# Two transformer layers on one core: the experts' weights prepared by one load, cast, subtraction and store each, at other places of GpSimd's program

### What is the reference?

```python
x = x + _L0_attn_ref(_layernorm(x, axis=-1), ...)          # 16 heads of 8
x = x + _L0_xattn_ref(ctx_1024, ctx_1024, _layernorm(x, axis=-1), mask_1x1xSxS2_ik0, ...)
x = x + _L0_ffn_ref(_layernorm(x, axis=-1), ...)
x = x + _L1_attn_ref(...)                                  # 16 query heads, one key and value head
x = x + _L1_xattn_ref(...)
x = x + _L1_ffn_ref(...)
...
h = jax.nn.gelu(jnp.einsum('bsd,edi->bsei', x, ew1) + eb1)  # E = 8 experts, 128 -> 512
all_outputs = jnp.einsum('bsei,eid->bsed', h, ew2) + eb2    # 512 -> 128
...
return x + _mlp(x, sh_w1, sh_b1, sh_w2, sh_b2) + moe_out    # one shared expert
```

### What was edited?

The host lays `w1` and `w2` of an expert side by side, so that one transfer of 512 KB loads both. One cast and one subtraction cover both, and one store of 512 KB writes the four halves. Experts take turns between two staging buffers and two buffers for the halves, so the load of the next is issued ahead of the cast of this one. The second buffers lie in the tile `on`, whose later users wait for the stores. The biases are split in a step of their own with one load. The experts move to other steps: none is left in the first cross-attention. The matmuls that keep TensorE busy (`warm`) read a constant instead of `xh`.

```diff
-            PREPARE_AT = {("mT", SELF0, 6): (0, 1), ("mT", SELF0, 10): (2, 3), ("mT", SELF0, 13): (4,), ("mT", CROSS0, 2): (5,),
-                          ("mT", CROSS0, 6): (6,), ("mT", CROSS0, 10): (7,), ("mT", CROSS0, 13): (8,),
-                          ("mT", SELF1, 1): (9,), ("mT", SELF1, 2): (10, 11), ("mT", SELF1, 6): (12,),
-                          ("mT", SELF1, 10): (13, 14), ("mT", SELF1, 12): (15,), ("mT", SELF1, 14): (16, 17)}
+            PREPARE_AT = {("proj", SELF0, 0, "k"): (0, 1, 2), ("ln", SELF0, 1): (3, 4), ("ln", SELF0, 2): (5, 6),
+                          ("ln", SELF0, 3): (7, 8), ("proj", SELF1, 1, "k"): (9, 10, 11, 12),
+                          ("proj", SELF1, 2, "k"): (13, 14, 15), ("proj", SELF1, 3, "k"): (16, 17)}
+            BIAS_AT = {("ln", SELF0, 2): 0, ("proj", SELF1, 1, "k"): 1}
...
+            def load_expert(n):
+                ly, e = divmod(n, E + 1)
+                if n >= 2:
+                    pool.wait_ge(sem("halves_low"), n - 1)
+                if ly and not e:
+
+                    pool.wait_ge(sem("mx_filled"), routed_down(FFN0, TILES - 1))
+                eng.dma_start(stage(n), a["w12"][ly, e]).then_inc(sem(f"expert_loaded{n % 2}"), 16)
+
             def prepare(n):
                 ly, e = divmod(n, E + 1)
...
-                eng.dma_start(w1f[:], a["w1"][ly, e]).then_inc(sem("expert_loaded"), 16)
-                eng.dma_start(w2f[:], a["w2"][ly, e]).then_inc(sem("expert_loaded"), 16)
-                pool.wait_ge(sem("expert_loaded"), 32 * (n + 1))
-                eng.tensor_copy(w1h[:, to, :], w1f[:]).then_inc(sem("halves_high"), 1)
-                eng.tensor_copy(w2h[:, to, :], w2f[:]).then_inc(sem("halves_high"), 1)
...
+                eng.tensor_copy(to[:, 0::2, :], stage(n)).then_inc(sem("halves_high"), 1)
+                pool.wait_ge(sem("halves_high"), n + 1)
+                eng.tensor_tensor(to[:, 1::2, :], stage(n), to[:, 0::2, :], ALU.subtract).then_inc(sem("halves_low"), 1)
                 if e:
-                    pool.wait_ge(sem("halves_low"), 2 * n + 2)
-                    for second, low, half in ((0, 0, w1h), (0, 1, w1l), (1, 0, w2h), (1, 1, w2l)):
-                        eng.dma_start(halves[ly, e - 1, second, :, low], half[:, to, :]).then_inc(sem("halves_stored"), 16)
+                    pool.wait_ge(sem("halves_low"), n + 1)
+                    eng.dma_start(halves[ly, e - 1], to).then_inc(sem(f"halves_stored{e % 2}"), 16)
+
+            def prepare_all(ns):
+                load_expert(ns[0])
+                for n, following in zip(ns, ns[1:] + (None,)):
+                    if following:
+                        load_expert(following)
+                    prepare(n)
...
-                for e in PREPARE_AT.get(key, ()):
-                    prepare(e)
+                if key in BIAS_AT:
+                    split_bias(BIAS_AT[key])
+                if key in PREPARE_AT:
+                    prepare_all(PREPARE_AT[key])
```

More of the change, by code:

```diff
@@ L44 @@
 NSUM = 3
+LAST_BEFORE_BIAS = (5, 9)
 ROW0 = D + E
@@ L116, in put, with warm @@
         helper[0] += h
+    def warm(n):
+        put("warm", n, len(steps))
     def norm(ph, b):
@@ L318, in ffn @@
                 put("bsum", k, h=1)
-                put("warm", 4)
+                warm(4)
                 put("passed", k)
             put("choose", h=1)
-            put("warm", 9)
+            warm(9)
             for x in ("a", "b", "c", "d"):
                 put("place" + x, h=1)
-                put("warm", 4)
+                warm(4)
             lists = [("list", c) for c in range(CHUNKS)]
@@ L328, in ffn @@
                 put(*x, h=1)
-                put("warm", 8)
+                warm(8)
             lists = lists[AHEAD // CHUNK:]
@@ L467, in build @@
         tokens1 = nc.dram_tensor("tokens1", (NT * P, D), F32).ap()
-        halves = nc.dram_tensor("halves", (2, E, 2, P, 2, F), F16).ap()
+        halves = nc.dram_tensor("halves", (2, E, P, 4, F), F16).ap()
         sums = [nc.dram_tensor(f"sums{k}", (NT * P + P, D), F32).ap() for k in range(NSUM)]
@@ L526, in build @@
         kB = kzf[:, nk:2 * nk].rearrange("p (h b c) -> p h b c", h=H1, b=B)
[L527 to L532, removed]
+        stage0 = sb("stage0", [P, 2, F])
+        wsplit = sb("wsplit", [P, 2, 4, F], F16)
+        w1h, w1l, w2h, w2l = (wsplit[:, :, k, :] for k in range(4))
         b1 = sb("b1", [P, 2, E + 1, FT])
@@ L539, in build, with stage, spare_split @@
         on_words = on[:].rearrange("p a g s -> p (a g s)")
+        def stage(n):
+            first = n // (E + 1) * 4 * S
+            return on_words[:, first:first + 2 * S].rearrange("p (k f) -> p k f", k=2) if n % 2 else stage0[:]
+        def spare_split(ly):
+            return on_words[:, ly * 4 * S + 2 * S:ly * 4 * S + 4 * S].bitcast(F16).rearrange("p (k f) -> p k f", k=4)
         def hidden_part(unit, low):
@@ L617, in build @@
         in_tile = cf[:, 0:2 * CHUNK * P // 2].bitcast(F16).rearrange("p (k n r) -> p k n r", k=2, n=CHUNK)
-        after = sb("after", [P, CHUNK, P], F16)
+        after = ont[:, 1, 0:CHUNK, 0:P // 2].bitcast(F16)
         within = ont[:, 0]
@@ L630, in routed_weights @@
             k = linear(ph, i) % NW
-            part = (w1f, w2f)[second][:].bitcast(F16) if k == 2 else words_w[second][:, 2 * F * k:2 * F * (k + 1)]
+            part = stage0[:, second, :].bitcast(F16) if k == 2 else words_w[second][:, 2 * F * k:2 * F * (k + 1)]
             return part.rearrange("p (v f) -> p v f", v=2)
@@ L853, in load_routed_first @@
                 sp.dma_start(routed_weights(0, ph, i),
-                             halves[LAYER[ph], bass.ds(expert_reg[ph, i], 1), 0].rearrange("o p v f -> (o p) v f"))\
+                             halves[LAYER[ph], bass.ds(expert_reg[ph, i], 1), :, 0:2].rearrange("o p v f -> (o p) v f"))\
                     .then_inc(sem(f"first_loaded{slot_no}"), 16)
@@ L859, in load_routed_second @@
                 sp.dma_start(routed_weights(1, ph, i),
-                             halves[LAYER[ph], bass.ds(expert_reg[ph, i], 1), 1].rearrange("o p v f -> (o p) v f"))\
+                             halves[LAYER[ph], bass.ds(expert_reg[ph, i], 1), :, 2:4].rearrange("o p v f -> (o p) v f"))\
                     .then_inc(sem(f"second_loaded{slot_no}"), 16)
@@ L925, in _ @@
                         sp.wait_ge(sem("st_filled"), at["sc", CROSS0, B * G - 1, 0, J - 1]["st"] + 1)
-                    sp.wait_ge(sem("halves_stored"), 16 * 4 * E * (LAYER[ph] + 1))
+                    for k in range(2):
+                        sp.wait_ge(sem(f"halves_stored{k}"), 16 * E // 2 * (LAYER[ph] + 1))
                     sp.wait_ge(sem("experts_known"), LAYER[ph] + 1)
@@ new lines, in _, with split_bias @@
+            BIAS_AT = {("ln", SELF0, 2): 0, ("proj", SELF1, 1, "k"): 1}
+            def split_bias(ly):
+                pool.wait_ge(sem("halves_low"), LAST_BEFORE_BIAS[ly])
+                if ly:
+                    pool.wait_ge(sem("mx_filled"), routed_down(FFN0, TILES - 1))
+                both = stage0[0:40, 0, :]
+                eng.dma_start(both, a["b1r"][ly]).then_inc(sem("b1_loaded"), 16)
+                pool.wait_ge(sem("b1_loaded"), 16 * (ly + 1))
+                pool.wait_ge(sem("rstd_ready"), finished["ln"])
+                pool.wait_ge(sem("cl_ready"), finished["proj"])
+                high = stage0[:, 1, :].bitcast(F16)[:, 0:F]
+                eng.tensor_copy(b1r[0:E, :], stage0[0:E, 0, :]).then_inc(sem("bias_split"), 1)
+                eng.tensor_copy(high[32:32 + E, :], stage0[32:32 + E, 0, :]).then_inc(sem("bias_split"), 1)
+                pool.wait_ge(sem("bias_split"), 3 * ly + 2)
+                eng.tensor_tensor(b1r[32:32 + E, :], stage0[32:32 + E, 0, :], high[32:32 + E, :], ALU.subtract)\
+                   .then_inc(sem("bias_split"), 1)
+                pool.wait_ge(sem("bias_split"), 3 * ly + 3)
@@ L983, in prepare @@
+            def load_expert(n):
[3 more added lines that the diff above has]
+                if ly and not e:
+                    pool.wait_ge(sem("mx_filled"), routed_down(FFN0, TILES - 1))
+                eng.dma_start(stage(n), a["w12"][ly, e]).then_inc(sem(f"expert_loaded{n % 2}"), 16)
             def prepare(n):
                 ly, e = divmod(n, E + 1)
-                to = 1 - ly if e else ly
-                if n:
-                    pool.wait_ge(sem("halves_low"), 2 * n)
@@ L988, in prepare @@
[L988 to L1006, removed]
@@ L1007, in prepare @@
-                eng.dma_start(w1f[:], a["w1"][ly, e]).then_inc(sem("expert_loaded"), 16)
-                eng.dma_start(w2f[:], a["w2"][ly, e]).then_inc(sem("expert_loaded"), 16)
-                pool.wait_ge(sem("expert_loaded"), 32 * (n + 1))
-                eng.tensor_copy(w1h[:, to, :], w1f[:]).then_inc(sem("halves_high"), 1)
-                eng.tensor_copy(w2h[:, to, :], w2f[:]).then_inc(sem("halves_high"), 1)
-                pool.wait_ge(sem("halves_high"), 2 * n + 1)
```

(40 more changed lines are left out.)

### Where does the old version spend its time?

How to read it: one execution, slowest core, us unless ns; L and a number is a source line. 1 busy time by engine, 2 the same in 40 slices (tenths; PEclk the granted TensorE clock), 3 DMA queues, 4 the chain that set the end, 5 groups by cost and what they waited for, 6 DMA issues and landing times.

```text
span 1171.9 us, 23386 instructions
## 1 busy us (share of the span) xinstructions
PE 940.6 (80%) x7557; PEld 489.6 (42%) x7557; DVE 754.2 (64%) x1982; ACT 625.1 (53%) x1174; POOL 410.5 (35%) x452
## 2 busy tenths in 40 slices
PE   3988888888898978887752988998888998839882
PEld 1222222222455545477640222222224777529871
DVE  3787778873534467877522887879836565585554
ACT  1365666757545661066641487767774443615551
POOL 6100441441333231378872153314430000017772
PEclk8597779879989989999985598979989999859997
DMA  6020212310212100388865031103110000027875
GB/s 217 1 97 8 94 64 83 138 37 15 82 63 83 58 10 1 90 219 224 221 136 157 19 101 50 55 22 103 58 56 1 1 10 19 10 63 226 277 240 182
DMA packets 80232, 105.24 MB, mean 90 GB/s; under 512 B 12118, under 2 KB 52599, under 8 KB 79540
## 3 DMA queue, kind: packets, MB, share of 16 engines
q1 hardware_dynamic: 64676, 75.45, 20.5%
q0 software_dynamic: 15440, 28.29, 9.4%
HBM read 75.79 MB, written 28.44 MB: 89 GB/s over the span
## 4 chain that ended last, share of the span: by engine, by line
PE 41%; DVE 14%; issue 9%; DMA 8%; POOL 6%; ACT 4%; SPq 1%; POOLq 0%; DVEq 0%; ACTq 0%
PE pv L1465 6%; PE mx L1411 5%; DMA sums<-rope,target 3%; PE small L1441 3%; DVE mneg L1818 2%; PE small L1339 2%; PE small L1341 2%; PE small L1340 2%; POOL sums L1120 1%; DMA w2f<-in_w 1%; PE small L1500 1%; PE small L1472 1%; PE mx L1560 1%; PE mx L1339 1%; POOL on L1025 1%
## 5 line engine op out<-in xcount | busy, mean ns | idle before, releaser
L1213 ACT ACTIVATE pt<-small 128x512 f32<-128x512 f32 (+1 forms) x608 | 330.9, 599 | 198.3 <-PE small L1441 118.6
L1818 DVE TENSOR_REDUCE mneg<-mx 128x1 f16<-128x512 f32 x512 | 320.9, 684 | 94.1 <-PE mx L1411 92.4
L1411 PE MATMUL mx<-ks,qs 32*128 32x512 f16 x512 | 145.1, 442 | 55.2 <-DVE mneg L1818 33.7
L1465 PE MATMUL pv<-pt,va 128*32 128x512 f32 x1024 | 160.7, 704 | 2.6 <-ACT pt L1213 2.3
L1040 POOL TENSOR_TENSOR rstd<-veps,minus_half 128x4 f32<-128x4 f32 x24 | 25.0, 1044 | 336.0 <-DVE veps L1764 336.0
L1441 PE MATMUL small<-qm,ks 32*128 32x512 f16 x512 | 133.7, 425 | 7.1 <-ACT pt L1213 7.1
L1411 PEld LDWEIGHTS mx<-ks,qs 32*128 32x128 f16 x512 | 33.0, 93 | 247.2 <-issue 222.9
L1025 POOL DMA_INDIRECT on<-tokens,source x78 | 79.3, 1017 | 85.5 <-DVE source L1988 33.0
L1055 POOL TENSOR_TENSOR cl<-cf,ch 128x512 f16<-128x512 f32 (+1 forms) x21 | 23.9, 1137 | 158.6 <-ACT ch L1136 158.6
L1652 PE MATMUL small<-of_expert,b1r 128*128 128x128 f16 x312 | 70.5, 226 | 3.5 <-issue 1.8
L1289 ACT ACTIVATE va<-small 128x512 f32<-128x512 f32 x78 | 46.5, 596 | 49.6 <-PE small L1341 47.7
(11 more groups left out here) (359 smaller groups left out, 2298.5 us busy)
## 6 DMA issues: line engine op xcount, KB each, us to landing
ks<-halves SPq DMA_DIRECT2D x52, 256.0 KB
qs<-halves SPq DMA_DIRECT2D x52, 256.0 KB
w1f<-halves SPq DMA_DIRECT2D x26, 256.0 KB
w2f<-halves SPq DMA_DIRECT2D x26, 256.0 KB
qs<-planes SPq DMA_DIRECT2D x48, 128.0 KB, 2.2
planes<-ch SPq DMA_DIRECT2D x40, 128.0 KB, 2.3
w1f<-in_w POOLq DMA_DIRECT2D x18, 256.0 KB, 2.9
w2f<-in_w POOLq DMA_DIRECT2D x18, 256.0 KB, 3.1
```

Source lines behind the costliest of these rows:

```text
L1213: eng.activation(pt[0:rows, t % NPT, :], small[0:rows, score_bank[u], :], ACT.Exp, scale=scale)\
L1411: mm(mx[:, u % NMX, :], qs[r, slot_of[ph, n], tile(qt)], ks[r, ks_slot[ph, n], :], start=True, stop=True)\
L1465: last = mm(out, vals, pt[:, t, :], start=kt == 0, stop=kt == QT - 1)
L1818: eng.tensor_reduce(mneg[:, n % 2, qt, r:r + 1], mx[:, u % NMX, :], AX.X, ALU.max, negate=True)\
```

### What were the times without the change?

| | |
|---|---|
| profiled execution | 1174.06 us, span 1171.9 us |
| TensorE (PE) busy | 940.6 us, 80% |
| VectorE (DVE) busy | 754.2 us, 64% |
| ScalarE (ACT) busy | 625.1 us, 53% |
| GpSimd (POOL) busy | 410.5 us, 35% |
| chain that ended last | PE 41%, DVE 14%, issue 9%, DMA 8%, POOL 6%, ACT 4% |
| second self-attention | about 640 to 870 us |

### Did it help?

Change in run time: +2.0%.

The changed kernel takes 1191.55 us (median of 4 runs, 1188.7 to 1197.09); the kernel before took 1168.55 us beside it (1162.29 to 1178.3). The ratio is 1.0195, with a 95% interval of 1.011 to 1.028: about 23 us slower. The profiled executions, 1174.06 us before and 1188.7 us after, are 14.6 us apart. Ratios in this document are of fast runs alone, without executions in a slower state, and medians are of all runs, so the two can differ by some us.

A forecast was written before the change was run, and what follows sets the result against it. In the self-attentions TensorE leads with VectorE in lockstep, so a VectorE instruction waiting on GpSimd stops both. Removals minus 10 us, additions plus 17, so about 7 us slower: 1172 us, range 1156 to 1188.

The forecast's parts named there:

- the late groups: Second self-attention: experts ahead of short operations cost 12 us of waits and 4 to 6 us of lowered clock, plus 17.
- How late each group would be: Second self-attention: four experts and biases make an add 4 us late, three experts an rstd 8 us, the last pair 3 us.
- What the waits would cost: Second self-attention: buffered maxima hide perhaps 1 us of each late group, so the waits cost 12 us.
- The clock behind the waits: Second self-attention: lowered clock adds 4 to 6 us to the 12 us of waits.
- The first layer: First self-attention and first cross-attention: experts removed from their old places give back 10 us in the sum.
- The 6 to 7 us: End of the first self-attention: gain from removing the expert that held rstd back and left VectorE idle for 3.39 us.
- The cap of 3 us: First cross-attention: losing its experts, said to be five, gains 3 us at most, from plane loads that ran beside their transfers.
- The form: Whole kernel: the prediction's sum has no term for a cost of the new form.

### Why was the prediction wrong in size and right in direction?

The forecast was 1172 us, 1156 to 1188, likeliest within 2% and a little slower; the kernel took 1191.55 us, 1.95% slower. The direction was right, and so was the mechanism, short operations that come late behind experts. What failed is the price: the late groups were put at 17 us, and their stage alone gave back 29.1 us when they were moved. And one term was put at nothing, the new form, which costs 1.0 to 1.4%, some 12 to 17 us.

**The main cause.** In the second self-attention three groups of experts stand in GpSimd's queue ahead of two `rstd` operations and an add to `x` that VectorE needs at once. With only these groups changed (the second and third moved behind the `rstd` that they held up, the biases and one expert of the first moved to an earlier step), and every load, cast, subtraction and store in its new form, the kernel took 1152.26 us, a ratio of 0.9811 (0.9735 to 0.9887) to the kernel before, where the changed one has 1.0195. The stage goes from 205.9 to 176.8 us.

- *How late each group would be.* Said: 4, 8 and 3 us, from the durations of the cast, the subtraction and the load. Measured as VectorE's waits: 4.62, 8.58 and 3.22 us. Right.
- *What the waits would cost.* Said: 12 us, as maxima already queued hide 1 us each. Too low: with the groups moved, the time in which TensorE is not busy falls by 16.7 us in this stage. The hiding is not what failed. At the three places TensorE waited 5.20, 9.78 and 1.93 us for maxima; with the groups moved it waited 1.41 us at the second and third, so the third late `rstd` cost it only 0.5 us. Two costs were left out. TensorE waited 2.5 us for loads of the projected queries, as the experts' loads ran beside them: at the second group they took 4.9 to 6.9 us to land instead of 2.1 to 3.8 us. And behind the second group the late `xn` ran beside GpSimd's adds to `x` and took 4.21 instead of 1.11 us. No run separates these two from the late `rstd`, as one move of the group removes all three.
- *The clock behind the waits.* Said: 4 to 6 us. Of the terms in the sum this was the most undersized: the same matmuls kept TensorE busy for 12.4 us longer, at a granted clock of 0.84 where the kernel without the waits has 0.94. Behind the 8.58 us wait the granted clock was 0.69 over 40 us; with that group alone moved it was 0.95, and the piece around it took 57.99 instead of 74.74 us, 6.0 us of that in TensorE's busy time. It had fallen before that wait: behind the wait of 2.09 us for a load of queries two matmuls of scores took 0.59 us, where two took 0.39 us ahead of it. The forecast had one wait of 3.39 us with 10 us at 0.50 behind it to go by. "TensorE: Matmul & The Clock Gate" in the Trainium skill (Part 1, on the clock gate) says that the slow clock is the state of rest and that activity releases it; the trace agrees as far as it goes, as the granted clock is low right behind the stretch in which TensorE stood still.
- *The first layer.* Said: 10 us back, 6 to 7 of them by the end of the first self-attention and at most 3 in the first cross-attention. With the first layer's experts put back, the kernel took 1206.89 us, so their move gives 10 us by the ratios and 15 us by the medians, with the second layer's late groups in place. Between two kernels in neither of which a group of the second layer is late it is more, 1181.7 against 1152.26 us, though the second layer's groups stand at other places there too, and the traces of these two, of executions of 1167.7 and 1167.22 us, do not show where the 29 us lie. The 6 to 7 us have no measured size: VectorE's wait of 3.39 us is gone, but the first self-attention took 212.0 and 213.6 us with it and 208.8, 211.1 and 194.0 us in three kernels without it, as the granted clock differed. The cap of 3 us was too low (and the count of experts there, said to be five, is four): the first cross-attention took 141 and 147 us in two traces of the kernel before, and 134.7 to 137.4 us in three kernels without experts in it. Without them TensorE's waits for the loads of the projections were 3.9 to 4.1 us instead of 6.9 and 8.4 us, and the granted clock was 0.95 to 0.97 instead of 0.91 and 0.94. A stage in which no operation was late was read as one with next to nothing to gain.
- *The form.* The forecast gave the new form no cost. It has one: with every expert at its old place the new form took 1181.7 us and, again, 1186.12 us, ratios of 1.0099 (1.0054 to 1.0144) and 1.0144 (1.0081 to 1.0207). No trace shows a wait that accounts for it, and its cause stays open. The nearest sign is the first cross-attention with the experts in it, which took 147.1 to 153.4 us in three traces of the new form and 141.1 and 147.0 us in two of the old.

So the measured 1.95% is the sum of three parts, by the ratios: the form, plus 1.0%; the second layer's new places, plus 1.8% (from 1.0099 to 1.0277); the first layer's, minus 0.8% (from 1.0277 to 1.0195). With the repeat of the form alone, 1.0144, the first two parts would be 1.4% and 1.3%. The parts are not independent: with the first layer's new places, the second layer's cost 3.8% (from 0.9811 to 1.0195).

### What carries over to other kernels?

An engine's idle time is only a place for long work if the next short operation in its queue is not needed before that work ends; so put the long work right behind the short operation, not ahead of it. Here the kernel took 1191.55 us one way and 1152.26 us the other. Price a stall of a tightly coupled pair of engines above its wait: here a group that made VectorE wait 8.6 us cost 16.7 us, with the slower clock, a late load of queries and a slowed operation beside the wait. And compare stages over several traces before a gain of a few us is read from one, as one program's stage differed by 6 us between two of them.

### What was not expected of the hardware?

- The first self-attention, with the same instructions, took 208.8, 211.1 and 194.0 us in three kernels that do not differ before its end, with the granted clock at 0.82, 0.81 and 0.92. That is 17 us, as much as most effects studied here, with no wait for GpSimd in it to tell them apart.
- Four `xn` operations of VectorE took 4.21 us at 736.12, while GpSimd's adds to `x` ran from 736.05 to 739.98, and 1.11 us at 804.99, with no such work beside them. Of the four, the three that began during the adds took 1.29 to 1.42 us each, and the one that began at their end 0.33 us. "SBUF — State Buffer" in the Trainium skill (Who interferes with whom) says that VectorE, in some of its modes, and GpSimd take turns at one pair of ports, each for a whole instruction; these rows agree with it, though no run tested it alone.
